# Pacing of the row sends, and the place of four sums into x, in a mixture-of-experts kernel

**Profile.** How to read it: one execution, slowest core, us unless ns; L and a number is a source line. 1 busy time by engine, 2 the same in 40 slices (tenths; PEclk the granted TensorE clock), 3 DMA queues, 4 the chain that set the end, 5 groups by cost and what they waited for, 6 DMA issues and landing times. The chain is left out here.

```text
span 2870.6 us, 53452 instructions
## 1 busy us (share of the span) xinstructions
PE 2682.9 (93%) x18798; PEld 1682.7 (59%) x18798; DVE 1752.6 (61%) x3427; ACT 1597.3 (56%) x2651; POOL 823.9 (29%) x1189
## 2 busy tenths in 40 slices
PE   5999998998599989999999999999999999996997
PEld 3555565654488745555555555555555555554886
DVE  7777777785466745555655555555556655555666
ACT  2666666765544455555555555565565555554443
POOL 4142422526156311111111111112122122221652
PEclk8999999999799989999999999999999999998998
DMA  6500000001334268888878887777777788886222
GB/s 108 81 16 16 8 15 16 16 8 37 116 114 150 75 157 189 191 190 188 196 184 189 191 188 180 184 185 178 181 187 185 178 195 198 199 198 209 67 87 86
DMA packets 190428, 383.17 MB, mean 133 GB/s; under 512 B 45281, under 2 KB 100714, under 8 KB 188810
## 3 DMA queue, kind: packets, MB, share of 16 engines
q1 hardware_dynamic: 181578, 362.55, 52.9%
q0 software_dynamic: 8640, 17.84, 1.8%
HBM read 38.10 MB, written 39.86 MB: 27 GB/s over the span
## 5 line engine op out<-in xcount | busy, mean ns | idle before, releaser
L3007 DVE STREAM_TRANSPOSE m_turned<-m_sig 128x1024 f32<-128x1024 f32 x512 | 613.9, 1228 | 482.3 <-ACT m_sig L2777 470.4
L2777 ACT ACTIVATE m_sig<-m_f_ps 128x1024 f32<-128x1024 f32 x512 | 496.5, 1022 | 285.4 <-PE m_f_ps L2609 285.1
L2622 PE MATMUL m_v_ps<-m_sig,m_tok 128*64 128x512 f32 x2048 | 497.5, 606 | 0.0
L2634 PE MATMUL m_v_ps<-m_sigT,m_tok 128*64 128x256 f32 x4064 | 461.0, 379 | 1.2 <-DMA m_sigT<-m_turned 1.2
L1207 DVE TENSOR_REDUCE a_maxima<-a_bank 128x1 f32<-128x512 f32 (+4 forms) x624 | 366.9, 642 | 122.1 <-PE a_bank L707 75.4
L894 ACT ACTIVATE a_prob<-a_bank 128x512 f32<-128x512 f32 (+1 forms) x608 | 322.5, 585 | 198.1 <-PE a_bank L719 194.6
L2609 PE MATMUL m_f_ps<-m_swap,m_own 64*128 64x512 f32 x1536 | 417.4, 404 | 8.0 <-DMA m_swap<-m_own 4.6
L2609 PE MATMUL m_f_ps<-m_own,m_swap 64*128 64x512 f32 x1536 | 417.7, 404 | 0.0
L2634 PEld LDWEIGHTS m_v_ps<-m_sigT,m_tok 128*64 128x64 f32 x4064 | 290.3, 137 | 197.9 <-issue 62.6
L2873 POOL TENSOR_TENSOR m_own<-m_uv,m_own 128x1024 fp32r<-128x1024 f32 x64 | 151.9, 2374 | 733.0 <-ACT m_own L2756 733.0
L2609 PEld LDWEIGHTS m_f_ps<-m_swap,m_own 64*128 64x128 f32 x1536 | 270.5, 186 | 103.0 <-issue 46.9
(11 more groups left out here) (506 smaller groups left out, 4252.9 us busy)
## 6 DMA issues: line engine op xcount, KB each, us to landing
m_sigT<-m_turned SPq DMA_DIRECT2D x2042, 128.0 KB, 2.3
m_swap<-m_own SPq DMA_DIRECT2D x64, 256.0 KB, 3.2
f_t_rows<-f_sent_rows SPq DMA_DIRECT2D x142, 65.0 KB, 2.0
f_sent_rows<-a_proj SPq DMA_DIRECT2D x34, 260.0 KB, 9.0
k_apart<-a_kT SPq DMA_DIRECT2D x64, 128.0 KB, 2.4
m_swap<-m_own SPq DMA_DIRECT2D x64, 128.0 KB, 3.1
f_h<-back_rows SPq DMA_DIRECT2D x8, 512.0 KB, 5.7
rows<-back_rows SPq DMA_DIRECT2D x6, 512.0 KB, 4.2
```

What stands on the lines that cost most here:

```text
L2622: mm = pe.matmul(v2_ps[h * RANK:(h + 1) * RANK, :], tok[p][:, 0, j + s * SIDE, :], sig[j % 2][s][:, h * HALF:(h + 1) * HALF], start=(j == ...
L2634: mm = pe.matmul(v1_ps[h * RANK:(h + 1) * RANK, g * 2 * P:(g + 1) * 2 * P], tok[p][:, 1, jj, :], sigT[g][:, :, 2 * h:2 * h + 2, jj, :].rea ...
L2777: act.activation(sig[j % 2][s][:, :], f_ps[s][:, :], ACT.Sigmoid).then_inc(sig_ready, 1)
L3007: dve.transpose(turned[g][:, :, q, :, :], sig[j % 2][s][:, :].rearrange("p (t j a) -> p j t a", j=4, a=STACK)).then_inc(turn_ready, 1)
```

**Starting point.**

| what | before |
|---|---|
| time, median of 3 | 2873.87 us |
| the profiled execution's own time | 2872.38 us |
| its span | 2870.6 us |
| TensorE busy | 2682.9 us, 93% |
| VectorE busy | 1752.6 us, 61% |
| ScalarE busy | 1597.3 us, 56% |
| GpSimd busy | 823.9 us, 29% |

**Task.**

```python
def ffn(x, ln1_g, ln1_b, attn_w, ln2_g, ln2_b, gate_w, gate_proj, up_proj, down_proj):
    h = x + jnp.einsum('bsh,oh->bso', _layer_norm(x, ln1_g, ln1_b), attn_w)
    t = _layer_norm(h, ln2_g, ln2_b).reshape(-1, H)
    logits = jnp.einsum('th,eh->te', t, gate_w)
    top_vals, top_idx = jax.lax.top_k(logits, 2)
    rw = jax.nn.softmax(top_vals, axis=-1)
    ...
    for e in range(8):
        g, u = t @ gate_proj[e].T, t @ up_proj[e].T
        out = out + comb[:, e:e + 1] * ((silu(g) * u) @ down_proj[e].T)
    return h + out.reshape(B, S, H)

x = x + attention(_layernorm(x), ...)
x = x + ffn(_layernorm(x), ...)
x = x + message(_layernorm(x), ...)
x = x + ffn(_layernorm(x), ...)
```

**Patch.** In attention each early send first waits until TensorE has filled the score unit beside which it stands. In the feed-forward passes the four groups of late rows are added into x right after their plain part is made, ahead of the late sends, in 4 sums of 512 columns instead of 8 of 256. The late sends start at block 2 instead of 4 and go three per two blocks instead of two per block, and the scatters' pacing starts at block 23 instead of 20.

```diff
--- before.py
+++ after.py
@@ -1057,9 +1057,10 @@
                 pool.wait_ge(head_taken, len(STEPS))
                 pool.tensor_tensor(xs, xs, own, ALU.add).then_inc(early_summed, 1)
 
-            def send(j):
+            def send(u, j):
 
                 t, choice = divmod(j, TOP)
+                u.wait_full(pool)
                 pool.wait_ge(places_ready, 1)
                 pool.wait_ge(rows_kept, t // 2 + 1)
                 if j == 0:
@@ -1097,7 +1098,7 @@
                     elif what == "add_rows":
                         add_rows(n)
                     elif what == "send":
-                        send(n)
+                        send(u, n)
                 return projects
 
             u = Units(0, 0)
@@ -1504,13 +1505,11 @@
     HALF_TILES = ALL // HALVES
     FLAT = HALF_TILES * EXPERTS
     SENT = TOP * HALF_TILES
-    SEND_FROM, SCATTER_FROM, EACH = 4, 20, 2
+    SEND_FROM, SCATTER_FROM, EACH = 2, 23, 2
     PAIRS = GTOK // 2
     AHEAD, TURNS = 2, 3
     GROUPS_BEFORE = HALF_GROUPS
-    SUM_COLS = ALL * DIM // (2 * GROUPS_ALL)
-    SUM_PARTS = 2 * (GROUPS_ALL - GROUPS_BEFORE)
-    SUMS_FROM, BACK_AFTER, ADDS_FROM, ADDS_PAIR = 18, HALF_NB + 12, HALF_NB + 7, 3
+    BACK_AFTER, ADDS_FROM, ADDS_PAIR = HALF_NB + 12, HALF_NB + 7, 3
     with ExitStack() as ctx, ExitStack() as phase:
         def sb(n, shape, dt=F32):
             return ctx.enter_context(nc.sbuf_tensor(f"{name}_{n}", shape, dt))
@@ -1667,7 +1666,7 @@
 
             def bring_back(a):
 
-                sp.wait_ge(x_summed, SUM_PARTS)
+                sp.wait_ge(x_summed, GROUPS_ALL - GROUPS_BEFORE)
                 for i, s in enumerate(scattered):
                     sp.wait_ge(s, scattered_by((HALF_NB, NB)[a], i))
                 rows = back_rows[0:DUMP, :].rearrange("(t p n) e -> p t n e", p=P, n=TOP)
@@ -2005,20 +2004,18 @@
 
             for g in groups(1):
                 plain_rows(g)
+            for g in groups(1):
+                pool.wait_ge(added, PAIRS * (g - GROUPS_BEFORE + 1))
+                cols = slice(g * COLS, (g + 1) * COLS)
+                pool.tensor_tensor(k["x"][:, cols], k["x"][:, cols], h[:, cols], ALU.add).then_inc(x_summed, 1)
             pool.wait_ge(places_ready, 1)
             pool.wait_ge(norm_kept, GROUPS_ALL - GROUPS_BEFORE)
             for j in range(SENT):
-                paced(SEND_FROM + j // EACH, j % EACH)
+                step, second = divmod(4 * j // 3, 2)
+                paced(SEND_FROM + step, second)
                 send(1, j)
             for n in range(NB):
                 scatter(n)
-                part = n - SUMS_FROM
-                if 0 <= part < SUM_PARTS:
-                    if not part:
-                        pool.wait_ge(added, PAIRS * (GROUPS_ALL - GROUPS_BEFORE))
-                    from_col = GROUPS_BEFORE * COLS + part * SUM_COLS
-                    cols = slice(from_col, from_col + SUM_COLS)
-                    pool.tensor_tensor(k["x"][:, cols], k["x"][:, cols], h[:, cols], ALU.add).then_inc(x_summed, 1)
 
         @block.vector
         def _(dve):
```

**After the run.** Run time stayed within half a per cent, up by 0.42%.

| what | before | after |
|---|---|---|
| time, median of 8 runs each | 2874.03 us (2870.4 to 2876.32) | 2885.91 us (2883.79 to 2887.42) |
| ratio after / before | | 1.0042, 95% interval 1.0031 to 1.0053 |
| the profiled execution's own time | 2872.38 us | 2886.83 us |
| its span | 2870.6 us | 2885.1 us |
| TensorE busy | 2682.9 us | 2684.9 us |

What follows compares the result with a forecast made beforehand. TensorE was taken to set the pace in both feed-forward passes' expert blocks, GpSimd being the side worker. 2873.9 before + 9.3 for waits at block 25 + 1 for attention = 2884 us, 8 times in 10 within 2877 to 2892.

Steps and rivals of the forecast that it cites:

- The place of the wait: Feed-forward block 25: TensorE waits for late rows, 4.4 us in the second pass, 4.4 to 5 in the first, together 9.3.
- The 0.6 us that the first pass might have paid for weight stores: First feed-forward pass: wait of 4.4 to 5 us, as its loads share SyncE's queue with weight stores.
- The clock: A fall of TensorE's clock in the new gaps would come on top; left to the range, not in the sum.
- The attention term: Attention: a wait added to GpSimd's sends can't bring its mask step forward and may push it back, 1 us.
- The sums term: Feed-forward expert blocks: GpSimd's row sums hold up nothing, so moving them out of the scatters counts 0.
- The way to a faster kernel that the prediction named: Unbunched sends relieve attention's mask step, 6.9 us return, late loads land in time: 2867 us; faster by over 0.2%: 0.08.

**Why the prediction was right, and which of its terms were not.**

**The main cause.** The new pacing holds the last of 32 late row sends to block 22 instead of block 19, and block 25, the first that reads those rows, then isn't loaded when TensorE wants to transpose them (it makes one row transpose a block, 2.83 us apart, and numbers 24, 25 and 26 belong to blocks 24, 25 and 26). TensorE, the engine that sets the pace, starts there 4.15 us late in the first feed-forward pass and 4.0 us late in the second, and then runs at 1.2 GHz for some microseconds, which costs 1.8 us in the first pass and 2.4 us in the second. That makes 12.4 us; the medians moved by 11.9 us, from 2874.03 to 2885.91. The new pacing put alone into the old kernel took 2885.22 us beside 2875.18 before, and its trace too loses 12.4 us at these two places; the changed kernel with its late sends back at two per block from block 4 took 2874.5 us.

**The place of the wait was right, and its size nearly.** The prediction counted the last send's block from the pacing formula, moved it by three block steps of 2.83 us, and added 2.3 us for the send to land and 2.0 us for the load: a wait of 4.4 us in the second pass, 4.4 to 5 us in the first. Measured were 4.0 and 4.15 us. The send started exactly where it was put: three blocks are 8.5 us after its old place at 2703.98, 2712.47 us, and with the 7.3 us by which this execution already ran late, 2719.8; the trace has 2719.78. It landed in 2.3 us. The load took 1.8 us instead of 2.0; the other 0.2 us is the prediction's rounding (2712.47 + 2.3 + 2.0 is 2716.8, 4.2 us after 2712.56). The 0.6 us that the first pass might have paid for weight stores in the same queue was not there: the load of block 25 is issued first, at 862.00 us, and the stores follow it.

**The clock was the missing term.** The prediction left a fall of TensorE's clock to the range and put nothing in the sum. The granted clock fell to 0.50 in both passes, and the step from transpose 25 to 26 took 5.26 us instead of 2.83 in the second pass and 4.49 us in the first. With 1.8 and 2.4 us this is 4.2 us, a third of the loss. With the sends one block earlier the wait was 1.37 and 1.02 us, the clock stayed at 1.00 and the kernel took 2876.71 us. The Trainium skill says of this, in "TensorE: Matmul & The Clock Gate", section "HAM oscillation — how this bites in real kernels", that a wait for data can throttle TensorE again, so that the next work starts cold. By that section a wait costs more than its length; this case's trace agrees, 4.0 us of wait and 2.4 us of slow clock in the second pass. In the first pass the fall came later: the granted clock read 1.00 from 860 to 864 us, through the wait, then 0.81 and 0.50 in the next two stretches of 2 us, with TensorE back at work since 863.85.

**The attention term was too large.** GpSimd makes attention's sends and its mask step in turn. The prediction said that a wait added to the sends can't bring the mask step forward, which held, and added 1 us for pushing it back, of which the trace shows 0.2 us. TensorE's wait on the mask step was 6.9 us before and 7.1 us after. The kernel with this wait kept but the old late sends was at 0.9995 of the time before (interval 0.9985 to 1.0004), so a full 1 us lies only just inside its interval. The sends moved into time that GpSimd had spent idle.

**The sums term, 0, was right.** GpSimd makes the four sums into x (1.27 us each) ahead of the late sends, where it had been idle, and the same run bounds their effect, together with that of the waits in attention and of the later scatters, at 1.2 us.

The predicted 2884 us lay 1.9 us under the measured 2885.91 us. That closeness is in part luck, as errors offset each other: the waits were taken 1.1 us too long in sum (9.3 against 8.2), attention nearly 1 us too dear, and the clock, 4.2 us, was missing.

**The way to a faster kernel that the prediction named, 2867 us, needed two things:** a gain in attention, and late rows that land in time. Neither came. When the rows did land in time, in the kernel with sends two blocks earlier, the time was 2874.05 us, that of before: attention had nothing to give.

**What to carry to other kernels.**

When a side engine's work is spread over a loop, find the first step of the loop that reads all of it, count from the pacing formula when the last piece ends, and add its landing and the load behind it; the mean rate says nothing of this. Here three sends per two blocks from block 2 end three blocks later than two per block from block 4, and 4 us of spare became 4 us of wait. Where the waiting engine is TensorE and sets the pace, put the slow stretch after the wait into the sum, and look for it in the granted clock: moving the late sends one block earlier gave back 9.3 us in the traces, of which only 5.5 us was wait.

**What the runs showed of the hardware.**

- After waits of 4.0 us (f1) and 3.9 us (f2) TensorE's granted clock fell to 0.50; in f2 13 matmuls ran in 4 us of busy time instead of 28. In f1 the fall came after TensorE had started again, in f2 during the wait. After waits of 1.37 and 1.02 us at the same place the clock stayed at 1.00.
- A wait of the same length does not cost the same slow clock each time: 1.8 us (f1) and 2.4 us (f2) in the changed kernel, 2.5 us (f1) and 1.7 us (f2) in the kernel before with the new pacing alone.
- In eight of twelve passes (two in each of six profiles) the last late send let the load behind it start 2.3 to 2.4 us after its own start (2719.78 to 2722.09, 859.60 to 862.00). In two it took 2.6 and 2.9 us, and in two 4.1 and 4.2 us (850.62 to 854.73, 2709.64 to 2713.86). The Trainium skill, in "DMA: Bandwidth & Descriptors", section "Anatomy of one DMA — SWDGE (gpsimd) path", puts a fixed cost of about 2 us on such a DMA, most of it the receipt of the last write. The 2.3 us agree; no run here shows what they consist of, and the 4.1 and 4.2 us stay unexplained.
- Parts of the kernel that the change doesn't touch moved by up to 3.3 us between single executions (transpose number 0 of f1 at 778.00 and at 781.27 us), so a difference of two profiled spans (14.5 us here) can be some microseconds off that of the medians (11.9 us).
